# A decoder layer on one core: another order for weight splits, aggregates, differences and rebuildings on VectorE, ScalarE and GpSimd

## The chip, the core and the metric

One core of a Trainium2 chip runs the whole program. Its engines are TensorE (PE, with its weight loads PEld), VectorE (DVE), ScalarE (ACT), GpSimd (POOL) and SyncE (SP), which issues the DMAs. The metric is the device time of one execution in microseconds (us), as the median of several.

## What is computed

One layer of a decoder with its norms behind the residuals, in float32: self attention, attention to a context, and a feed-forward network whose weights are rebuilt from a sign and a mean.

```python
x = _layernorm(x + attn(x, w_qkv, w_o))                 # 8 x 128 rows of 512
x = _layernorm(x + xattn(x, ctx, ctx, Wq, Wk, Wv, Wd))  # 32 heads of 128, 8 groups
def _binary_diff_weight(w, base):
    d = w - base
    return base + jnp.mean(jnp.abs(d)) * jnp.sign(d)
W1, W2, W3 = (_binary_diff_weight(w, m) for w, m in ((w1, m1), (w2, m2), (w3, m3)))
h = jax.nn.silu(x @ W1.T) * (x @ W3.T)                  # 1792 wide
x = _layernorm(x + h @ W2.T)
```

## The kernel before

Every float32 product is made of three matmuls in a rounded format (`split_product`): both operands are split into a rounded part (`_h`, made on ACT) and the rest (`_l`, made on DVE or POOL), and high x high, high x low and low x high are summed in PSUM. So every operand passes two engines before PE can use it. The order of each engine's instructions is written out by hand, one function per engine; semaphores tie the engines together, and each engine runs its list strictly in order.

**Cross attention** runs in 8 groups of heads (g) of 8 batch rows (b); one pair is a unit, s = 8g + b. PE does for each unit `cross_turn` (transposes the probabilities), `cross_out` of the unit before (12 matmuls), `cross_values` (3 matmuls) and `cross_scores` of a later unit. Behind `cross_values(s)` come `attended_round(s)` on ACT (writes aT_h) and `attended_rest(s)` on DVE (aT_l), which `cross_out(s)` needs; ahead of `cross_values(s)` come `probs_round` (pT_h) and `probs_rest` (pT_l). `wd_round` and `wd_rest` split the four weight tiles of a group for `cross_out`. Softmax takes `mask_and_max` on DVE, `exps` on ACT, `inverse_sums` on DVE and `normalise` on POOL. The last group, units 56 to 63 (`last_group` in each engine's list), also does the norm of each batch row: DVE adds `cross_out` to the residual (`cross_add`), takes statistics (`moments_of`: bn_stats, bn_aggr into moments, varep), POOL raises to the power -1/2 (`deviation`), and DVE scales (`layer_norm`). PE then transposes the rows (`turn_rows` into x2T), `x2_round` and `x2_rest` split them. Beside this the first feed-forward weights are rebuilt: `difference` on POOL (w - mean, in place in fw), `sign` on ACT, `rebuild` on DVE (mean + coefficient x sign, into wf), each for (p, m): piece p of the inner width, m = 0, 1, 2 for W1, W3, W2. `w13_round` on ACT and `w13_rest` on POOL split W1 and W3 of piece 0.

**The feed-forward network** goes through 7 pieces (p) of 256, called passes here. In passes 0 and 1 PE does four `gate_up(p, h, c)` and eight `ffn_out(p, h, t)`; `gate` on ACT takes silu, `multiply` on DVE makes the product in its PSUM bank, `hidden_round` and `hidden_rest` split it into hT_h and hT_l. `ffn_add` on DVE adds a bank of `ffn_out` to the residual xs, and `ffn_out` of the next half writes a bank only when that is done (`ffn_added`). From pass 2 on a piece is made with 7 products in place of 8 (`fproduct(p, j, m)`, a scheme with sums of blocks): `fcombine`, `fx_round` and `fx_rest` make the four combined row blocks T1 to T4 once, during passes 0 and 1; for each pass POOL makes the weight sums (`fweight_sums` into ws) and the low parts (`block_low`), ACT the high parts (`block_high`), and `w2_round` on ACT and `w2_rest` on DVE split W2. `add_gate`, `add_up`, `multiply_added` and `gate_added` put a quarter of the hidden values (C11, C22, C21, C12) together from the products. ACT, POOL and DVE prepare pass p + 1 during pass p of PE.

SP's list loads fw and fm of a piece (`f_load`) as soon as the `rebuild` that used the buffer is done.

Of the kernel before, what the change touches and what calls it, by code (L numbers as in the profile page):

```python
# [30 lines left out]
NB = 8  # L31
# [3 lines left out]
NE = 4  # L35
# [31 lines left out]
def decoder_layer(nc, consts_d, x_d, xT_d, ctxT_d, wk_d, wv_d, wqkv_d, wo_d, wq_d, wd_d, fw_d, fm_d, out_d, v_d):  # L67
    with ExitStack() as ctx:
# [245 lines left out]
        T1, T2, T4, T3 = range(4)  # L314
# [247 lines left out]
        def _(pe):  # L562
# [405 lines left out]

            pe.wait_ge(pT_l_ready, 64)
            turn_rows(4, X2_BANK[4], NB + 5, x2T_turned)  # L970
            pe.wait_ge(aT_l_ready, 64)
            turn_rows(5, X2_BANK[5], NB + 6, x2T_turned)

            def gate_up(p, h, c):
                u = 2 * h + c
# [62 lines left out]
            pe.wait_ge(x2T_h_ready, 4)  # L1038
            pe.wait_ge(x2T_l_ready, 4)
            gate_up(0, 0, 0)  # L1040
            pe.wait_ge(cross_added, 64)
            turn_rows(6, X2_BANK[6], NB + 7, x2T_turned)
            turn_rows(7, X2_BANK[7], NB + 8, x2T_turned)
# [29 lines left out]
        def _(act):  # L1073
# [240 lines left out]
            def last_group():  # L1314
                g = NG - 1
                for b in range(NB):
                    s = 8 * g + b
                    if b == 0:
                        attended_round(s - 1)
                    probs_round(s, b)  # L1320
                    if b < 7:
                        exps(A_UNITS + s + 1, (b + 1) % 4)
                    attended_round(s)
                    if b == 0:
                        for e in range(NE):
                            wd_round(g, e, False)
                    if b == 1:
                        v_round(g, 1)
                    if b >= 6:
                        w13_round(b - 6)  # L1330
                    if b in (3, 4, 6):
                        sign(0, {3: 0, 4: 1, 6: 2}[b])
                    if b >= 6:
                        x2_round(2 * (b - 6))
                        x2_round(2 * (b - 6) + 1)

            def w13_round(c):

# [27 lines left out]


            x2_round(4)
            x2_round(5)
            w2_round(0)  # L1370

            def gate(p, u):
# [52 lines left out]
                act.activation(silu[:, u % 2, :], silu[:, u % 2, :], ACT.Silu).then_inc(silu_done, 1)  # L1425

            gate(0, 0)
            x2_round(6)
            x2_round(7)
            whole_round(0, 0)  # L1430
            for b in range(4, NB):
                x2_keep(b)
# [5 lines left out]
            whole_round(0, 2)  # L1438
            w1_round(0)
            w1_round(1)  # L1440
            fx_round(T1)
            gate(0, 3)
            whole_round(0, 3)
            w1_round(2)
            w1_round(3)
            sign(1, 2)
            sign(2, 0)
            sign(2, 1)
# [20 lines left out]
            for p in range(2, NP):  # L1469
                more = p + 1 < NP  # L1470
                fkeep(p, 0, 0)
                fkeep(p, 0, 1)
                sign(p, 2)
                if more:
                    block_high(p + 1, 0)
                gate_added(p, 0, 1)
                if more:
                    block_high(p + 1, 1)
                hidden_round(p, C11, 0, 0, 3)
                fkeep(p, 2, 0)  # L1480
                fkeep(p, 2, 1)
                if more:
                    block_high(p + 1, 2)
                fkeep(p, 3, 0)
                fkeep(p, 3, 1)
                if more:
                    block_high(p + 1, 3)
                w2_round(p)
                gate_added(p, 1, 2)
                if more:  # L1490
                    block_high(p + 1, 4)
                gate_direct(p)
                hidden_round(p, C22, 1, 1, 7)
                if more:
                    block_high(p + 1, 5)
                hidden_round(p, C21, 0, 1, 2)
                gate_added(p, 3, 3)
                hidden_round(p, C12, 1, 0, 3)
                if more:
                    block_high(p + 1, 6)  # L1500
                if p + 2 < NP:
                    sign(p + 2, 0)
                    sign(p + 2, 1)
# [33 lines left out]
        def _(pool):  # L1537
# [184 lines left out]
            def last_group():  # L1722
                for b in range(NB):
                    s = 8 * (NG - 1) + b
                    if b < 7:
                        normalise(A_UNITS + s + 1, (b + 1) % 4)
                    if b >= 2:
                        deviation(NB + b - 2, b - 2)
                    if b >= 6:
                        w13_rest(b - 6)  # L1730
                    if b in (2, 3, 5):
                        difference(0, {2: 0, 3: 1, 5: 2}[b])

# [3 lines left out]
            for g in range(1, NG - 1):  # L1737
                middle_group(g)
            last_group()
            deviation(2 * NB - 2, NB - 2)  # L1740
            deviation(2 * NB - 1, NB - 1)


# [14 lines left out]
            difference(2, 1)  # L1758
            for p in range(2, NP):
                fweight_sums(p)  # L1760
                for j in range(3):
                    block_low(p, j)
                if p + 1 < NP:
                    difference(p + 1, 0)
                block_low(p, 3)
                if p + 1 < NP:
                    difference(p + 1, 1)
                block_low(p, 4)
                block_low(p, 5)
                difference(p, 2)  # L1770
                block_low(p, 6)

# [37 lines left out]
        def _(dve):  # L1810
# [117 lines left out]
                dve.tensor_copy(wq_h[:, e, :, :].rearrange("p k d -> p (k d)"), wq_r[:, e % 2, :])\  # L1928
                   .then_inc(wq_h_ready, 1)

            def moments_of(n, b, i, rows_ready, count):

                dve.wait_ge(rows_ready, count)
                if i == 0:
                    dve.wait_ge(ln_done, LN0 + n)
                dve.memset(gate_mark[:, 4:5], 0.0)
                dve.bn_stats(stats[:, i, :], xs[:, b, :]).then_inc(stats_done, 1)
                dve.wait_ge(stats_done, n + 1)
                dve.memset(gate_mark[:, 4:5], 0.0)
                dve.bn_aggr(moments[:, i, :], stats[:, i, :]).then_inc(moments_done, 1)  # L1940
# [234 lines left out]
            def last_group():  # L2175
                g = NG - 1
                for b in range(NB):
# [5 lines left out]
                        query_add(g, 13)  # L2183
                    if b < 7:
                        inverse_sums(A_UNITS + s + 1, (b + 1) % 4)
                    add_before(g, b)
                    if b >= 1:
                        moments_of(NB + b - 1, b - 1, b - 1, cross_added, s)
                    attended_rest(s)
                    if b < 6:  # L2190
                        next_mask(s, b)
                    if b == 0:
                        for e in range(NE):
                            wd_rest(g, e)
                        dve.wait_ge(co_sum, NCO)
                        dve.tensor_reduce(csum3[:, 0:3], csum[:, :, :].rearrange("p n m -> p m n"), AXX,
                                          ALU.add).then_inc(cototal_ready, 1)
# [2 lines left out]
                    if b == 3:  # L2200
                        dve.wait_ge(cototal_ready, 2)
                        dve.tensor_scalar(coeff[:, :], bank[0][:, 0:3], 1.0 / (INTER * DM), None, ALU.mult)\
                           .then_inc(coeff_ready, 1)
                    if b >= 2:
                        layer_norm(NB + b - 2, b - 2, b - 2)
                    if b in (4, 5):
                        rebuild(0, b - 4)
                    if b >= 6:
                        x2_rest(2 * (b - 6))
                        x2_rest(2 * (b - 6) + 1)  # L2210

            layer_norm(NB - 1, NB - 1, 0)
            for b in range(4, 7):
# [13 lines left out]
            moments_of(2 * NB - 1, NB - 1, NB - 1, cross_added, 64)  # L2227
            x2_rest(4)
            layer_norm(2 * NB - 1, NB - 1, NB - 1)
            x2_rest(5)  # L2230
            rebuild(0, 2)

            def multiply(p, u, up):
# [60 lines left out]
                multiply(p, u, up)  # L2294

            whole_hidden(0, 0)
            x2_rest(6)
            x2_rest(7)
            whole_rest(0, 0)
            w2_rest(0)  # L2300
            rebuild(1, 0)
            whole_hidden(0, 1)
            whole_rest(0, 1)
            rebuild(1, 1)
            fcombine(T1)
            whole_hidden(0, 2)
            whole_rest(0, 2)
            w1_rest(0)
            w1_rest(1)
            fcombine(T3)  # L2310
            whole_hidden(0, 3)
            whole_rest(0, 3)
# [145 lines left out]
```

## Time and profile before

| | us |
|---|---|
| median of 3 runs (987.71 to 988.04) | 987.97 |
| the profiled execution | 986.83 |
| its span, first to last instruction | 985.0 |
| PE busy | 950.3 |
| DVE busy | 659.7 |
| ACT busy | 556.0 |
| POOL busy | 516.5 |

A timeline row reads: start in us, duration in us, engine, line, operation, output<-inputs, shape, count; behind it, in brackets, how long the engine stood idle before and which engine's work ended that. Where rows are merged (x2, x4) the duration runs from the first start to the last end. The last group of cross attention takes 704 to 755 us, pass 0 starts at 755.6, pass 2 at 817.7, pass 3 at 848.9.

### The profile page before, as it was taken

To read this page: it belongs to the slowest core of one execution; us is meant where nothing else is said; L and a number is where in the kernel's file an instruction comes from. 1 tells how busy PE (TensorE), PEld (TensorE's weight loads), DVE (VectorE), ACT (ScalarE), POOL (GpSimd) and SP (SyncE) were. 2 spreads that over 40 slices of the span, in tenths; PEclk is the share of its full clock that TensorE was granted. 3 is DMA by queue.
4 is the path that set the end of the run, shared out by engine and by line. 5 is a ranking of instruction groups with operands and counts; after the bars stand their busy time and mean duration, and the time that the engine had idled before them with its cause. 6 is when DMAs were issued, how large, how long until landed. Compare 5 with 4: busy or idle time off the path is not lost.

```text
span 985.0 us, 15915 instructions
## 1 busy us (share of the span) xinstructions
PE 950.3 (96%) x4686; PEld 756.2 (77%) x4686; DVE 659.7 (67%) x2147; ACT 556.0 (56%) x1693; POOL 516.5 (52%) x501
## 2 busy tenths in 40 slices
PE   7999999999999999999999999999999999999996
PEld 5776666666578888888888888888777788777885
DVE  4656777667744756675747566574788988867657
ACT  4137777676854565464656556465555545545535
POOL 1025555555516656555555655554245678767513
PEclk9999999999999999999999999999999999999998
DMA  6740000000213225142422414242132233222102
GB/s 232 224 140 22 23 23 22 16 19 23 87 38 97 61 80 160 49 140 81 140 81 64 157 49 140 81 140 59 44 137 103 105 128 128 86 87 86 44 1 85
DMA packets 78259, 85.65 MB, mean 87 GB/s; under 512 B 4576, under 2 KB 55904, under 8 KB 78176
## 3 DMA queue, kind: packets, MB, share of 16 engines
q1 hardware_dynamic: 78016, 84.38, 26.5%
q8 instruction: 39, 0.64, 0.3%
q14 instruction: 44, 0.36, 0.1%
q10 hardware_dynamic: 160, 0.26, 0.1%
HBM read 78.34 MB, written 6.29 MB: 86 GB/s over the span
## 4 chain that ended last, share of the span: by engine, by line
PE 78%; DVE 6%; issue 6%; ACT 4%; POOL 3%; DMA 2%; SPq 0%; POOLq 0%; DVEq 0%; ACTq 0%
PE bank L564 15%; PE bank L566 14%; PE bank L565 14%; PE bank L813 5%; PE bank L872 4%; PE bank L875 4%; PE bank L874 4%; PE bank L699 3%; PE bank L1033 2%; PE bank L823 2%; PE bank L1034 2%; PE bank L1035 2%; PE bank L707 2%; PE bank L722 2%; POOL prob L1540 1%
## 5 line engine op out<-in xcount | busy, mean ns | idle before, releaser
L1540 POOL TENSOR_TENSOR prob<-prob,rinv 128x512 f32<-128x512 f32 x128 | 138.5, 1082 | 291.2 <-DVE rinv L1904 291.2
L1138 ACT ACTIVATE prob<-prob,nmax 128x128 f32<-128x128 f32 x512 | 198.6, 395 | 4.2 <-DVE nmax L1896 4.2
L1896 DVE CUSTOM_DVE_ANT_0 prob<-bank,consts 128x128 f32<-128x128 f32 x512 | 117.6, 285 | 36.9 <-issue 36.7
L564 PE MATMUL bank<-wd_h,aT_h 128*128 128x512 f32 x256 | 101.3, 396 | 5.1 <-DVE aT_l L2030 3.2
L2037 DVE TENSOR_TENSOR xs<-bank,xs 128x512 f32<-128x512 f32 x64 | 44.1, 689 | 89.7 <-PE bank L566 89.7
L566 PE MATMUL bank<-wd_h,aT_l 128*128 128x512 f32 x256 | 99.9, 390 | 0.0
L565 PE MATMUL bank<-wd_l,aT_h 128*128 128x512 f32 x256 | 99.9, 390 | 0.0
L1138 ACT ACTIVATION_READ_ACCUMULATOR prob<-prob,nmax 128x1 f32 x512 | 99.3, 194 | 0.0
L1221 ACT ACTIVATE aT_h<-bank 128x512 fp32r<-128x512 f32 x64 | 38.1, 596 | 92.4 <-PE bank L566 90.6
L2030 DVE TENSOR_TENSOR aT_l<-bank,aT_h 128x512 fp32r<-128x512 f32 x64 | 44.0, 688 | 39.0 <-ACT aT_h L1221 36.7
L813 PE MATMUL bank<-kT,qc 128*128 128x128 f32 x512 | 67.4, 275 | 0.0
L699 PE MATMUL bank<-bd,qT 128*128 128x512 f32 x128 | 65.1, 591 | 0.0
L1588 POOL TENSOR_TENSOR cw<-cw,cm 128x384 f32<-128x384 f32 x56 | 61.0, 1089 | 6.2 <-DMA cm<-fm_dram 5.9
L813 PEld LDWEIGHTS bank<-kT,qc 128*128 128x128 f32 x512 | 63.1, 192 | 1.0
L707 PEld LDWEIGHTS bank<-consts,prob 128*128 128x128 f32 x256 | 30.3, 140 | 43.5 <-issue 22.0
L564 PEld LDWEIGHTS bank<-wd_h,aT_h 128*128 128x128 f32 x256 | 48.1, 188 | 17.4 <-DVE aT_l L2030 5.8
L1147 ACT ACTIVATE pT<-bank 128x512 f32<-128x512 f32 x64 | 37.9, 593 | 39.0 <-PE bank L707 21.9
L2253 DVE TENSOR_TENSOR xs<-bank,xs 128x512 f32<-128x512 f32 x56 | 37.6, 687 | 29.9 <-PE bank L566 29.8
L1640 POOL TENSOR_TENSOR fw<-fw,fm 128x1024 f32<-128x1024 f32 x21 | 54.5, 2598 | 5.9 <-DMA fm<-fm_dram 3.5
L566 PEld LDWEIGHTS bank<-wd_h,aT_l 128*128 128x128 f32 x256 | 48.1, 188 | 10.5
L565 PEld LDWEIGHTS bank<-wd_l,aT_h 128*128 128x128 f32 x256 | 48.1, 188 | 9.9
L1886 DVE TENSOR_TENSOR bd<-bank,consts 128x1024 f32<-128x1024 f32 x32 | 38.8, 1216 | 15.6 <-ACT qT L1133 15.6
(213 smaller groups left out, 2718.9 us busy)
## 6 DMA issues: line engine op xcount, KB each, us to landing
cw<-fw_dram SPq DMA_DIRECT2D x56, 192.0 KB, 2.8
cm<-fm_dram SPq DMA_DIRECT2D x56, 192.0 KB, 2.9
fw<-fw_dram SPq DMA_DIRECT2D x21, 512.0 KB, 3.8
fm<-fm_dram SPq DMA_DIRECT2D x21, 512.0 KB, 4.8
wd_r<-wd_dram SPq DMA_DIRECT2D x32, 256.0 KB, 4.8
wraw<-wq_dram SPq DMA_DIRECT2D x12, 512.0 KB, 4.7
v_scratch<-v_st SPq DMA_DIRECT2D x16, 256.0 KB, 3.0
v_r<-v_scratch SPq DMA_DIRECT2D x16, 256.0 KB, 3.2
```

What stands on the lines that cost most here:

```text
L564: pe.matmul(out, lh, rh, start=first, stop=False)
L565: pe.matmul(out, lh, rl, start=False, stop=False)
L566: return pe.matmul(out, ll, rh, start=False, stop=last)
L699: pe.matmul(bank[2 + g % 2][:, :], qT[:, j, :], bd[:, j, bass.ts(g % 2, NE), :], start=True, stop=True).then_inc(scores_ready, 1)
L707: mm = pe.transpose(bank[4 + g % 2][:, bass.ts(e, P)], prob[:, g % 4, e, :], ident)
L813: mm = pe.matmul(bank[1 + b % 2][:, bass.ts(e, P)], qc[:, e, bass.ts(b, P)], kT[:, g, bass.ts(b, P)], start=(e == 0), stop=(e == NE - 1), ...
L1138: a = act.activation(prob[:, i, e, :], prob[:, i, e, :], ACT.Exp, bias=nmax[:, i, e:e + 1], scale=-1.0, accum_out=rsum[:, i, e:e + 1])
L1540: pool.tensor_tensor(prob[:, i], prob[:, i], bcast(rinv[:, i, :], P, True), ALU.mult)\
L1588: pool.tensor_tensor(cw[:, :, :], cw[:, :, :], cm[:, :, :], ALU.subtract).then_inc(co_sub, 1)
L1640: pool.tensor_tensor(fw[:, m, :], fw[:, m, :], fm[:, m, :], ALU.subtract).then_inc(fd_ready[m], 1)
L1896: m = dve.tensor_tensor_reduce(prob[:, i, e, :], score_bank[:, bass.ts(e, P)], cmask, -scale, 3.4e38, ALU.add, ALU.min, nmax[:, i, e:e + 1])
L2037: dve.tensor_tensor(xs[:, b, :], bank[6 + b % 2][:, :], xs[:, b, :], ALU.add)\
```

## The change

No arithmetic is added or taken away; instructions change places.

- Cross group 7, unit 56 (b = 0): ACT and DVE split three of the four weight tiles ahead of aT_h(56) and aT_l(56), the fourth behind; before, all four came behind.
- Units 57 to 63: DVE's `moments_of` is cut in two. bn_stats stays ahead of aT_l, bn_aggr and varep (`aggregate`) go behind it.
- `rebuild(0,1)` moves from unit 61 to unit 63, behind pT_l(63); `sign(0,2)`, the first two `x2_round` and `w13_round(0)` on ACT, and `x2_rest(0)` and `(1)` on DVE move to unit 63 ahead of aT; POOL's `w13_rest` goes behind the group's loop.
- PE transposes row block 5 behind `gate_up(0,0,0)` instead of ahead of it, and ACT and DVE split it there.
- Pass 0: `rebuild(1,0)` behind the second multiply and hidden_rest, `fcombine(T1)` two steps later; `fx_round(T1)` later on ACT.
- Passes 2 on: on ACT `block_high(p+1,4)` and `(p+1,5)` go behind the rounding of C22 and C21; on POOL `difference(p+1,0)` and `(p+1,1)` go one block_low ahead each.

```diff
@@ PE, behind the last group @@
             turn_rows(4, X2_BANK[4], NB + 5, x2T_turned)
-            pe.wait_ge(aT_l_ready, 64)
-            turn_rows(5, X2_BANK[5], NB + 6, x2T_turned)
...
             gate_up(0, 0, 0)
+            pe.wait_ge(aT_l_ready, 64)
+            turn_rows(5, X2_BANK[5], NB + 6, x2T_turned)
@@ ACT, last group @@
+                    if b == 0:
+                        for e in range(3):
+                            wd_round(g, e, False)
+                    if b == 7:
+                        sign(0, 2)
+                        x2_round(0)
+                        x2_round(1)
+                        w13_round(0)
                     attended_round(s)
                     if b == 0:
-                        for e in range(NE):
-                            wd_round(g, e, False)
+                        wd_round(g, 3, False)
...
-                    if b >= 6:
-                        w13_round(b - 6)
-                    if b in (3, 4, 6):
-                        sign(0, {3: 0, 4: 1, 6: 2}[b])
-                    if b >= 6:
-                        x2_round(2 * (b - 6))
-                        x2_round(2 * (b - 6) + 1)
+                    if b in (3, 4):
+                        sign(0, b - 3)
+                    if b == 7:
+                        x2_round(2)
+                        x2_round(3)
+                        w13_round(1)
@@ ACT, passes 2 on @@
                 gate_added(p, 1, 2)
+                gate_direct(p)
+                hidden_round(p, C22, 1, 1, 7)
+                hidden_round(p, C21, 0, 1, 2)
                 if more:
                     block_high(p + 1, 4)
-                gate_direct(p)
-                hidden_round(p, C22, 1, 1, 7)
-                if more:
                     block_high(p + 1, 5)
-                hidden_round(p, C21, 0, 1, 2)
@@ ACT, passes 0 and 1 @@
             x2_round(4)
-            x2_round(5)
             w2_round(0)
...
             gate(0, 0)
-            x2_round(6)
-            x2_round(7)
+            for b in range(5, NB):
+                x2_round(b)
...
-            fx_round(T1)
             gate(0, 3)
...
             w1_round(3)
+            fx_round(T1)
@@ POOL, last group @@
-                    if b >= 6:
-                        w13_rest(b - 6)
...
+            w13_rest(0)
             deviation(2 * NB - 2, NB - 2)
+            w13_rest(1)
             deviation(2 * NB - 1, NB - 1)
@@ POOL, passes 2 on @@
                 fweight_sums(p)
-                for j in range(3):
-                    block_low(p, j)
+                block_low(p, 0)
+                block_low(p, 1)
                 if p + 1 < NP:
                     difference(p + 1, 0)
-                block_low(p, 3)
+                block_low(p, 2)
                 if p + 1 < NP:
                     difference(p + 1, 1)
-                block_low(p, 4)
-                block_low(p, 5)
+                for j in (3, 4, 5):
+                    block_low(p, j)
                 difference(p, 2)
@@ DVE, the helpers @@
+            def stats_of(n, b, i, rows_ready, count):
...
                 dve.bn_stats(stats[:, i, :], xs[:, b, :]).then_inc(stats_done, 1)
+
+            def moments_of(n, b, i, rows_ready, count):
+
+                stats_of(n, b, i, rows_ready, count)
+                aggregate(n, i)
+
+            def aggregate(n, i):
                 dve.wait_ge(stats_done, n + 1)
@@ DVE, last group @@
+                    if b == 0:
+                        for e in range(3):
+                            wd_rest(g, e)
+                    if b == 7:
+                        rebuild(0, 1)
+                        x2_rest(0)
+                        x2_rest(1)
                     add_before(g, b)
                     if b >= 1:
-                        moments_of(NB + b - 1, b - 1, b - 1, cross_added, s)
+                        stats_of(NB + b - 1, b - 1, b - 1, cross_added, s)
                     attended_rest(s)
+                    if b >= 1:
+                        aggregate(NB + b - 1, b - 1)
+                    if b == 0:
+                        wd_rest(g, 3)
...
+                    if b == 7:
+                        x2_rest(2)
+                        x2_rest(3)
                     if b >= 2:
                         layer_norm(NB + b - 2, b - 2, b - 2)
-                    if b in (4, 5):
-                        rebuild(0, b - 4)
-                    if b >= 6:
-                        x2_rest(2 * (b - 6))
-                        x2_rest(2 * (b - 6) + 1)
+                    if b == 4:
+                        rebuild(0, 0)
@@ DVE, pass 0 @@
             whole_hidden(0, 0)
-            x2_rest(6)
-            x2_rest(7)
+            for b in range(5, NB):
+                x2_rest(b)
             whole_rest(0, 0)
             w2_rest(0)
-            rebuild(1, 0)
             whole_hidden(0, 1)
             whole_rest(0, 1)
+            rebuild(1, 0)
             rebuild(1, 1)
-            fcombine(T1)
             whole_hidden(0, 2)
             whole_rest(0, 2)
             w1_rest(0)
             w1_rest(1)
+            fcombine(T1)
             fcombine(T3)
```

The order of DVE in the last group, from layer_norm of unit 61 to the statistics' end of unit 62. pT_l and aT_l are what PE waits for; wf is written by rebuild(0,1), xs<-bank is cross_add. Before:

```order
L1946 TENSOR_SCALAR xs<-xs,moments,rstd 128x512
L2052 SCALAR_TENSOR_TENSOR wf<-fw,coeff,fm 128x1024
L2025 TENSOR_TENSOR pT_l<-bank,pT_h 128x512
L1904 RECIPROCAL rinv<-rsum 128x4
L2037 TENSOR_TENSOR xs<-bank,xs 128x512
L1936 MEMSET gate_mark 128x1
L1937 BN_STATS stats<-xs 128x6
L1939 MEMSET gate_mark 128x1
L1940 BN_AGGR moments<-stats 128x2
L1942 TENSOR_SCALAR varep<-moments 128x1
L2030 TENSOR_TENSOR aT_l<-bank,aT_h 128x512
```

And after, up to the split of the next probabilities and the rebuild behind it:

```order
L1957 TENSOR_SCALAR xs<-xs,moments,rstd 128x512
L2036 TENSOR_TENSOR pT_l<-bank,pT_h 128x512
L1908 RECIPROCAL rinv<-rsum 128x4
L2048 TENSOR_TENSOR xs<-bank,xs 128x512
L1940 MEMSET gate_mark 128x1
L1941 BN_STATS stats<-xs 128x6
L2041 TENSOR_TENSOR aT_l<-bank,aT_h 128x512
L1950 MEMSET gate_mark 128x1
L1951 BN_AGGR moments<-stats 128x2
L1953 TENSOR_SCALAR varep<-moments 128x1
L1957 TENSOR_SCALAR xs<-xs,moments,rstd 128x512
L2036 TENSOR_TENSOR pT_l<-bank,pT_h 128x512
```

The rebuild left the place ahead of pT_l, and aggregate and varep went from ahead of aT_l to behind it; rebuild(0,1) follows on the last row shown.

The order of DVE in pass 0, from the split of the first hidden quarter to the third multiply (bank<-bank,silu); w_l<-wf,w_h of 128x1024 is w2_rest, wf is written by rebuild(1,0) and rebuild(1,1), x2f by fcombine(T1). Before:

```order
L2240 TENSOR_TENSOR hT_l<-bank,hT_h 128x512
L2064 TENSOR_TENSOR w_l<-wf,w_h 128x1024
L2052 SCALAR_TENSOR_TENSOR wf<-fw,coeff,fm 128x1024
L2236 TENSOR_TENSOR bank<-bank,silu 128x512
L2240 TENSOR_TENSOR hT_l<-bank,hT_h 128x512
L2052 SCALAR_TENSOR_TENSOR wf<-fw,coeff,fm 128x1024
L2271 TENSOR_TENSOR x2f<-x2f 128x1024
L2236 TENSOR_TENSOR bank<-bank,silu 128x512
```

And after:

```order
L2259 TENSOR_TENSOR hT_l<-bank,hT_h 128x512
L2075 TENSOR_TENSOR w_l<-wf,w_h 128x1024
L2255 TENSOR_TENSOR bank<-bank,silu 128x512
L2259 TENSOR_TENSOR hT_l<-bank,hT_h 128x512
L2063 SCALAR_TENSOR_TENSOR wf<-fw,coeff,fm 128x1024 x2
L2255 TENSOR_TENSOR bank<-bank,silu 128x512
```

rebuild(1,0) went behind the second multiply and its split, next to rebuild(1,1), and the fcombine left the stretch.

The order of POOL in one of the passes from 2 on, behind the weight sums: w_l is written by block_low, fw by difference. Before:

```order
L1653 TENSOR_TENSOR ws<-wf,ws 128x512
L1657 TENSOR_TENSOR w_l<-wf,w_h 128x512 x2
L1657 TENSOR_TENSOR w_l<-ws,w_h 128x512
L1640 TENSOR_TENSOR fw<-fw,fm 128x1024
L1657 TENSOR_TENSOR w_l<-ws,w_h 128x512
L1640 TENSOR_TENSOR fw<-fw,fm 128x1024
L1657 TENSOR_TENSOR w_l<-ws,w_h 128x512
L1657 TENSOR_TENSOR w_l<-wf,w_h 128x512
```

And after:

```order
L1657 TENSOR_TENSOR ws<-wf,ws 128x512
L1661 TENSOR_TENSOR w_l<-wf,w_h 128x512 x2
L1644 TENSOR_TENSOR fw<-fw,fm 128x1024
L1661 TENSOR_TENSOR w_l<-ws,w_h 128x512
L1644 TENSOR_TENSOR fw<-fw,fm 128x1024
L1661 TENSOR_TENSOR w_l<-ws,w_h 128x512 x2
L1661 TENSOR_TENSOR w_l<-wf,w_h 128x512
```

Each of the two differences of the next piece went ahead of one block_low.

## Rows read from the trace of the kernel before

**Rows 1.** The page, part 1: busy us, share of the span, instructions.

```profile
PE 950.3 (96%) x4686; PEld 756.2 (77%) x4686; DVE 659.7 (67%) x2147; ACT 556.0 (56%) x1693; POOL 516.5 (52%) x501
```

**Rows 2.** Waits of PE, 700 to 985: us in total, times, longest.

```profile
PE bank L564 <- DVE hT_l L2240: 3.3, 4, 0.9
PE bank L564 <- DVE aT_l L2030: 2.4, 5, 0.5
PE bank L564 <- DVE wd_l L2020: 1.6, 1, 1.6
PE bank L564 <- DVE pT_l L2025: 1.3, 2, 0.7
```

**Rows 3.** Timeline of PE, 704 to 875, matmuls behind a wait and two others.

```profile
712.13 0.47 PE L564 MATMUL bank<-wd_h,aT_h 128*128 128x512 f32 x1 [1.63 <-DVE wd_l L2020]
...
743.56 0.50 PE L564 MATMUL bank<-pT_h,vg_h 128*128 128x512 f32 x1 [0.72 <-DVE pT_l L2025]
...
751.98 0.49 PE L564 MATMUL bank<-wd_h,aT_h 128*128 128x512 f32 x1 [0.54 <-DVE aT_l L2030]
...
774.07 0.47 PE L564 MATMUL bank<-x2T_h,w_h 128*128 128x512 f32 x1 [0.90 <-DVE hT_l L2240]
...
820.19 0.40 PE L1035 MATMUL bank<-x2T_h,w_l 128*128 128x512 f32 x1
820.42 0.40 PE L564 MATMUL bank<-w_h,hT_h 128*128 128x512 f32 x1
...
874.49 0.50 PE L564 MATMUL bank<-w_h,hT_h 128*128 128x512 f32 x1 [0.79 <-DVE hT_l L2240]
```

**Rows 4.** Timeline of pass 3, 857 to 872: block_low, difference, w2_rest, block_high.

```profile
857.36 2.55 POOL L1657 TENSOR_TENSOR w_l<-wf,w_h 128x512 fp32r<-128x512 f32 x2
...
866.47 2.40 POOL L1640 TENSOR_TENSOR fw<-fw,fm 128x1024 f32<-128x1024 f32 x1
866.54 3.40 DVE L2064 TENSOR_TENSOR w_l<-wf,w_h 128x1024 fp32r<-128x1024 f32 x1 [0.46 <-ACT w_h L1351]
...
871.12 0.62 ACT L1402 ACTIVATE w_h<-ws 128x512 fp32r<-128x512 f32 x1
```

**Rows 5.** Timeline of DVE in pass 5: w2_rest.

```profile
928.98 1.23 DVE L2064 TENSOR_TENSOR w_l<-wf,w_h 128x1024 fp32r<-128x1024 f32 x1 [0.46 <-ACT w_h L1351]
```

**Rows 6.** Timeline of DVE in the last group, 733 to 752.

```profile
733.29 0.18 DVE L1940 BATCH_NORM_AGGREGATE moments<-stats 128x2 f32<-128x6 f32 x1
...
733.57 0.68 DVE L2030 TENSOR_TENSOR aT_l<-bank,aT_h 128x512 fp32r<-128x512 f32 x1
...
735.02 0.54 DVE L1946 TENSOR_SCALAR xs<-xs,moments,rstd 128x512 f32<-128x512 f32 x1
...
741.63 1.27 DVE L2052 SCALAR_TENSOR_TENSOR wf<-fw,coeff,fm 128x1024 f32<-128x1024 f32 x1
...
745.22 0.68 DVE L2030 TENSOR_TENSOR aT_l<-bank,aT_h 128x512 fp32r<-128x512 f32 x1
745.82 1.51 DVE L1946 TENSOR_SCALAR xs<-xs,moments,rstd 128x512 f32<-128x512 f32 x1
...
751.24 0.69 DVE L2030 TENSOR_TENSOR aT_l<-bank,aT_h 128x512 fp32r<-128x512 f32 x1
```

**Rows 7.** Timeline of DVE in pass 0, 768 to 773.

```profile
768.55 3.41 DVE L2052 SCALAR_TENSOR_TENSOR wf<-fw,coeff,fm 128x1024 f32<-128x1024 f32 x1
...
771.88 0.69 DVE L2236 TENSOR_TENSOR bank<-bank,silu 128x512 f32<-128x512 f32 x1
```

**Rows 8.** Timeline of ACT and DVE, 709 to 714, the weight split.

```profile
709.70 2.18 ACT L1209 ACTIVATE wd_h<-wd_r 128x512 fp32r<-128x512 f32 x4
...
711.30 2.49 DVE L2020 TENSOR_TENSOR wd_l<-wd_r,wd_h 128x512 fp32r<-128x512 f32 x4
```

**Rows 9.** Timeline of DVE, 817 to 822: fx_rest(T3), then four ffn_add.

```profile
817.17 2.33 DVE L2275 TENSOR_TENSOR fx_l<-x2f,fx_h 128x1024 fp32r<-128x1024 f32 x1
819.42 2.47 DVE L2253 TENSOR_TENSOR xs<-bank,xs 128x512 f32<-128x512 f32 x4
```

More of the change, by code:

```diff
@@ L1929, in wq_round @@
                    .then_inc(wq_h_ready, 1)
-            def moments_of(n, b, i, rows_ready, count):
+            def stats_of(n, b, i, rows_ready, count):
                 dve.wait_ge(rows_ready, count)
@@ L2192, in last_group @@
                     if b == 0:
-                        for e in range(NE):
-                            wd_rest(g, e)
                         dve.wait_ge(co_sum, NCO)
@@ L2229, in _ @@
             layer_norm(2 * NB - 1, NB - 1, NB - 1)
-            x2_rest(5)
             rebuild(0, 2)
```

## The prediction

> **What bounds the kernel now.** I read three views, from coarse to fine: the engine shares, the waits of PE in the last 285 us, and the timeline of the engines around each wait. The shares [rows 1] say that PE is the bound: 950 of 985 us busy, the next engine 67%. So an edit on DVE, ACT or POOL can only pay where PE stands waiting for one of them. The waits [rows 2] give all there is to win behind 700 us: 1.6 for a weight split (wd_l), 2.4 in five pieces for aT_l, 1.3 in two for pT_l, 3.3 in four for hT_l, together 8.6 us. The timeline [rows 3] says where they lie. A wait costs more than its idle time: matmuls of a stream start every 0.23 us but last 0.40 [rows 3], so 0.17 of overlap is lost, and the first one after a wait lasts 0.50. I price a wait at its idle time plus 0.27.
>
> One mechanism needs naming first. In pass 3, w2_rest on DVE takes 3.40 us and begins 0.07 after a GpSimd `difference` of 2.40 [rows 4]; in pass 5, where no such difference is left, the same instruction takes 1.23 [rows 5]. 2.33 of the 3.40 are the rest of the difference, so DVE did not share: it stood until GpSimd was done. The other long DVE rows with operands in SBUF fit: a layer_norm of 1.51 beside 0.54 [rows 6], a rebuild of 3.41 beside 1.27 [rows 6, 7]. DVE work that reads a PSUM bank (multiply, ffn_add) shows no such thing.
>
> **The change part by part.** The sum is made on the profiled execution (986.83 us, span 985.0), which is 1.14 under the median of the runs, 987.97; I give the median less the gain.
>
> *wd split, unit 56.* ACT rounds all four tiles after aT_h(56), at 709.70, and DVE splits them in 2.49 us from 711.30 on [rows 8]; cross_out(56) starts at 712.13 after 1.63 of waiting [rows 3]. Now three of the four come while PE is still in cross_out(55), since each tile is free as soon as that has used it. The three splits, 0.62 each [rows 8], then stand ahead of the residual add and aT_l(56) on DVE, and I expect the first to meet a normalise of GpSimd. So aT_l(56) comes some 0.5 later and cross_out(56) near 711.0: **-1.1** (bounds -0.6, if all three run late, and -1.6, the whole wait).
>
> *Aggregates behind aT_l, units 57 to 63.* Ahead of each aT_l stand aggregate and varep, 0.28 us (733.29 to 733.57) [rows 6]. Moved behind, cross_out can start 0.28 sooner in the four units 57 to 60, 1.1 together. But the same DVE work still has to be done before the next pT_l, and twice that is late next: in unit 59, where a v_rest meets a GpSimd difference, and in unit 61, behind rebuild(0,0), which stays. Those give back about 0.75: **-0.35** (0 to -1.1).
>
> *rebuild(0,1) out of unit 61.* It takes 1.27 at 741.63 [rows 6] right ahead of pT_l(62), for which PE waits 0.72 at 743.56 [rows 3]. Without it that wait is gone: 0.72 + 0.27 - 0.14 for what PE then meets anyway, **-0.85** (-0.6 to -1.0).
>
> *End of the group.* The x2_rest pair leaves the place ahead of pT_l(63), so its wait goes; but rebuild(0,1) and the pair now stand between pT_l(63) and aT_l(63), and cross_out(63) waits for that. From aT_l(62) to aT_l(63) DVE took 6.02 us (745.22 to 751.24) [rows 6]. Now: less 1.0 of layer_norm's 1.51, as w13_rest on GpSimd runs later; less some 0.3 that x2_rest waited; plus rebuild's 1.2; that is 5.9. So the gain at pT_l(63) is returned at cross_out(63): **-0.35** with the two parts' overlap (+0.5 to -0.9). On ACT aT_h(63) now stands behind sign(0,2), two x2_rounds and w13_round(0); these end about when cross_values(63) does, so PE covers them; without that cover each us is lost one to one. The transposition of block 5 only changes places with gate_up(0,0,0): 0.
>
> So far -2.65: first feed-forward product.
>
> *Pass 0.* gate_up(0,1,1) waits 0.90 at 774.07 for hT_l(0,1) [rows 3]. multiply(0,1) starts at 771.88 only because rebuild(1,0), 3.41 us from 768.55, is queued ahead of it [rows 7]. With both rebuilds behind, multiply follows its silu some 3 us sooner and hT_l is there about 1 us before PE needs it: **-1.15**, sum -3.8.
>
> *What is late next.* DVE is the busiest helper here, and its own chain is only as far ahead as the end of the last group, about 2.7: the same instructions follow, in another order, against GpSimd instructions that have moved by the same 2.7. That chain ends in fx_rest(T3) and ffn_add(1,0,0), which starts at 819.42 and lasts 0.6 to 0.7 [rows 9]; PE's ffn_out(1,1,0), at 820.42 [rows 3], needs that bank emptied. The slack is 0.3. PE 3.8 ahead meets DVE 2.7 ahead: PE waits there, and 2.7 + 0.3 - 0.1 = 2.9 stays. **+0.9**, sum -2.9. Bounds: nothing given back (0), or all but the 0.3 (+3.5), when DVE meets more GpSimd work than before.
>
> *Passes 2 to 4.* The three other waits for hT_l, 0.8 each (874.49 is one) [rows 3], come from w2_rest behind the difference, and from two block_highs of 0.62 ahead of the silu and the rounding of C21 on ACT [rows 4]. Both are attacked. difference(p+1,1) moves one block_low ahead, and difference(p+1,0) too. In pass 3 the first two block_lows end at 859.9 [rows 4]; 2.4 for the first difference, 1.0 that I expect it to lose to rebuild(3,2), and 1.3 for a block_low put the second at about 864.6 instead of 866.47 and its end near 867, so w2_rest ends near 868.1 to 868.5 instead of 869.94. In pass 5 the same chain with w2_rest of 1.23 left PE no wait. The price of one wait is 0.8 + 0.27, so 3.2 for three; the margin is under 0.8 us, and I take **-3.1** (-1.3, if only ACT's order helps, about 0.4 per pass, an estimate: one of the two 0.62, less what DVE's own order keeps; -3.4 at most). The block_highs now stand ahead of the gate of C12 instead; C12 is needed only a product of the next pass later, which covers them.
>
> Here the Trainium skill, page "SBUF — State Buffer", section "Who interferes with whom", says that VectorE with two SBUF inputs and a GpSimd instruction reading SBUF exclude each other for the whole instruction, whichever started first, and that the loser fully blocks. Rows 4 and 5 agree. By that rule any GpSimd instruction in flight will do: it makes the gain of these passes a matter of which one is running when w2_rest arrives, and if that is still the difference, the sum is rival A's.
>
> Sum: -1.1 - 0.35 - 0.85 - 0.35 - 1.15 + 0.9 - 3.1 = **-6.0**: 980.8 on the profiled execution, **982.0** as median.
>
> **The rivals.**
> A, the collision stays: GpSimd runs up to 1 us later than I reckon, since difference(p+1,0) may itself be held up by rebuild(p,2), and w2_rest still waits 2.3 us. For it: the margin is under 0.8. Against: two differences now lie ahead of a block_low that was between them. Passes 2 to 4 then bring 1.3: 2.9 + 1.3 = 4.2, 983.8.
> B, DVE gains no lead in passes 0 and 1: the same two rebuilds and the three fcombines meet more GpSimd work, and ffn_add(1,0,0) comes when it did. PE keeps 0.3 + 3.1 = 3.4: 984.6. With A too: 0.3 + 1.3 = 1.6, 986.4.
> C, nothing is given back at ffn_add: 2.9 + 0.9 + 3.1 and 0.3 = 7.2: 980.8, or less.
> D, slower. The same place as B, past zero: each further meeting of a DVE instruction with a whole difference in passes 0 and 1 puts ffn_add(1,0,0) 2.4 later, and PE waits one to one. The lead of 2.7 with the slack of 0.3 and the 3.1 behind it are used up by 6.1 / 2.4, so it decides from the third on; with four, +9.6 - 2.7 - 0.3 - 3.1 gives +3.5, 991.5. Five differences lie in that stretch, for it; against it, most were met by DVE before as well, and GpSimd stands idle for a DMA behind the first.
> That the change does not do what it says is out: the orders are written by hand, and the rows of the order show the moves.
>
> **How the numbers follow.** Chances: forecast 0.45, A 0.20, B 0.13, C 0.10, A with B 0.07, D 0.05. The likeliest gives 982.0. For eight in ten the range leaves out D and most of A with B above and the best part of C below: 979.8 to 985.6. Measurement tells 0.2%, 2.0 us, from no change: the forecast, A, B and C are faster by more (0.87 with a point taken off for what I overlook), A with B lies within (0.08), D is slower (0.05).
>
> **What would show it.** Right: cross_out(56) near 711 with a wait under 0.5; no wait for pT_l(62) and (63), but a new one of over 1 us for aT_l(63); none at gate_up(0,1,1); a new wait at ffn_out(1,1,0), for DVE's xs of ffn_add, of about 0.9; w2_rest of pass 3 under 2.2 us and no wait for hT_l in passes 2 to 4. Wrong: w2_rest at 3.4 (A); ffn_add(1,0,0) not 2 us ahead of 819.42 (B, D); waits at gate_up(1,0,1), whose splits come late when both rebuilds do; a wait of PE in a stretch that had none.

## The result, and the profile after

The changed kernel takes **978.71 us** (median of 4 runs, 978.42 to 979.71) against 987.84 for the kernel before on the same chip: ratio 0.9913, 95% interval 0.9896 to 0.9930. The forecast of 982.0 had the sign, but the time lies 1.1 us under the range: 9.1 us gained where 6.0 were forecast.

The page's first part after the change, beside [rows 1]: the span is 8.3 us shorter, PE's busy time only 2.0, so most of the gain is idle time of PE.

```profile
span 976.7 us, 15915 instructions
PE 948.3 (97%) x4686; PEld 756.7 (77%) x4686; DVE 654.1 (67%) x2147; ACT 557.8 (57%) x1693; POOL 519.8 (53%) x501
```

The waits of PE from 690 us to the end (us in total, times, longest). In [rows 2] they come to 8.6 us. Now the waits for hT_l and wd_l are gone, and 2.5 us are left.

```profile
PE bank L564 <- DVE aT_l L2041: 1.5, 2, 1.1
PE bank L564 <- DVE pT_l L2036: 1.0, 2, 0.6
```

The timeline of PE after the change: the four waits that are left (cross_out(56), cross_values(59), cross_values(61), cross_out(63)), then two matmuls without one: ffn_out(1,1,0), and the first of pass 3 that needs hT_l. They answer to [rows 3].

```profile
710.52 0.50 PE L564 MATMUL bank<-wd_h,aT_h 128*128 128x512 f32 x1 [0.41 <-DVE aT_l L2041]
...
724.50 0.50 PE L564 MATMUL bank<-pT_h,vg_h 128*128 128x512 f32 x1 [0.56 <-DVE pT_l L2036]
...
735.46 0.50 PE L564 MATMUL bank<-pT_h,vg_h 128*128 128x512 f32 x1 [0.47 <-DVE pT_l L2036]
...
748.62 0.50 PE L564 MATMUL bank<-wd_h,aT_h 128*128 128x512 f32 x1 [1.08 <-DVE aT_l L2041]
...
815.91 0.39 PE L564 MATMUL bank<-w_h,hT_h 128*128 128x512 f32 x1
...
867.59 0.39 PE L564 MATMUL bank<-w_h,hT_h 128*128 128x512 f32 x1
```

Two executions must be compared from one place, since their starts differ by more than some of the steps. I take the start of cross_values(55), 703.11 before and 702.69 after, ahead of all that was changed. The **lead** of a kernel at a place is how much sooner PE starts there than in the kernel before, both counted from that start. For the changed kernel, step by step:

| step (place where it is read) | forecast | lead gained | lead so far |
|---|---|---|---|
| weight split (cross_out(56)) | 1.1 | 1.19 | 1.19 |
| aggregates (cross_out(61)) | 0.35 | 0.38 | 1.57 |
| rebuild(0,1) out of unit 61 (cross_values(62)) | 0.85 | 0.87 | 2.44 |
| end of the group (gate_up(0,0,1)) | 0.35 | 0.48 | 2.92 |
| pass 0 (first ffn_out of pass 0) | 1.15 | 1.17 | 4.09 |
| late next (ffn_out(1,1,0)) | -0.9 | 0.00 | 4.09 |
| passes 2 to 4 (last matmul) | 3.1 | 3.84 | 7.93 |

The group and pass 0 came as forecast, with the new wait for aT_l(63), 1.08. Two steps did not: nothing was given back at ffn_out(1,1,0), and the three late hT_l were worth 0.74 more.

The rest of the 9.1 is not seen behind that place. With the same code ahead of it, cross_values(55) started at 702.29 to 706.01 in the profiles of this study. One piece of that is a wait for v_st, the staging tile of v, near 33 us: 0.78 in the kernel before, none in the changed one, 2.64 in the run b_first below, up to 2.78 in all. Others lie near 12, 369, 491 and 606 us. Timeline of PE, before and b_first:

```profile
32.81 0.47 PE L564 MATMUL bank<-wv_h,cT_h 128*128 128x512 f32 x1 [0.78 <-DVE v_st L1828]
```

```profile
33.41 0.47 PE L564 MATMUL bank<-wv_h,cT_h 128*128 128x512 f32 x1 [2.64 <-DVE v_st L1828]
```

So the leads below carry the argument; the gains of the medians agree with them to within 1.7 us.

### The profile page after: what moved, and what is told of

Read it like the earlier page. It is cut to its first block, busy times and chain, and to the rows that moved or that the text cites. A ratio compares the mean times of both kernels' runs of the same rounds, so it can differ in the third digit from the quotient of the medians.

```text
span 976.7 us, 15915 instructions
## 1 busy us (share of the span) xinstructions
PE 948.3 (97%) x4686; PEld 756.7 (77%) x4686; DVE 654.1 (67%) x2147; ACT 557.8 (57%) x1693; POOL 519.8 (53%) x501
## 4 chain that ended last, share of the span: by engine, by line
PE 85%; DVE 4%; issue 4%; ACT 3%; POOL 3%; DMA 0%; POOLq 0%; DVEq 0%; ACTq 0%
PE bank L564 17%; PE bank L566 16%; PE bank L565 16%; PE bank L813 5%; PE bank L872 4%; PE bank L875 4%; PE bank L874 4%; PE bank L699 3%; PE bank L1031 3%; PE bank L1033 3%; PE bank L1032 3%; PE bank L823 2%; PE bank L707 2%; PE bank L722 2%; POOL prob L1544 1%
```

## The experiments

Leads of all kernels at five places, in us:

| kernel | cross_out(61) | first ffn_out of pass 0 | ffn_out(1,1,0) | ffn_out(1,1,3) | end | median (before) |
|---|---|---|---|---|---|---|
| changed | 1.57 | 4.09 | 4.09 | 4.11 | 7.93 | 978.71 (987.84) |
| after_again | 1.58 | 4.16 | 4.16 | 4.18 | 8.01 | 980.19 (987.59) |
| a_group | 1.59 | 3.33 | 3.33 | 3.33 | 3.22 | 984.67 (987.32) |
| a_agg | 0.54 | 0.46 | 0.47 | 0.47 | 0.35 | 987.18 (987.59) |
| b_first | 0.06 | 1.28 | 1.28 | 1.30 | 2.13 | 985.71 (987.32) |
| b_reb | 0.07 | 1.29 | 1.29 | 1.31 | 2.14 | 985.94 (987.59) |
| c_late | 0.06 | 0.01 | 0.01 | 0.03 | 3.86 | 983.46 (987.32) |
| c_act | 0.08 | 0.03 | 0.03 | 0.04 | 1.47 | 985.82 (987.74) |
| c_pool | -0.04 | -0.07 | -0.07 | -0.05 | 3.78 | 983.06 (987.74) |
| late_add | 1.58 | 4.17 | 1.36 | -0.36 | 3.47 | 982.59 (987.74) |
| best1 | 2.09 | 4.70 | 4.01 | 3.91 | 7.74 | 979.96 (987.32) |
| best2 | 2.57 | 5.33 | 5.33 | 5.19 | 8.84 | 980.14 (987.74) |
| best2_again | 2.64 | 5.37 | 5.37 | 5.19 | 8.83 | 979.28 (987.59) |

**The three parts alone.** a_group takes all edits of the last group and of row block 5, b_first those of DVE and ACT in passes 0 and 1, c_late those of passes 2 on.

> Before, with the edits of the last cross group alone (and row block 5 behind the first feed-forward product). From the two traces the stages up to there gained 2.95 us, against 2.65 in the prediction. Both theories expect about 2.9 less than before, 984.9, with the waits of 0.90 at gate_up(0,1,1) and of 0.8 three times for hT_l still there. If it is clearly more or less than 2.9, the parts do not add up, and the lead of VectorE over PE at ffn_add(1,0,0) matters.

> Before, with the edits of passes 0 and 1 alone: rebuild(1,0) behind the second multiply, fcombine(T1) and fx_round(T1) later. Theory 1 (VectorE's lead is made in pass 0 itself, because its long SBUF instructions meet less of GpSimd's work): ffn_add(1,0,0) starts 1 us or more sooner than 819.42, PE has no wait at ffn_out(1,1,0), 1.2 less than before, 986.6. Theory 2 (the prediction's: VectorE's chain is only as far ahead as the last group's end, so here not at all): ffn_add(1,0,0) within 0.3 of 819.42, a wait of about 0.85 at ffn_out(1,1,0), 0.3 less than before, 987.5.

> Before, with the edits of passes 2 on alone (block_high later on ScalarE, difference one block_low sooner on GpSimd). Theory 1 (a wait of 0.8 for hT_l costs about 1.3 in all, since the matmuls around it are late or slow as well): 3.8 less than before, 984.0. Theory 2 (the prediction's price, 0.8 and 0.27): 3.1 to 3.2 less, 984.7. Either way w2_rest of passes 2 to 4 under 1.6 us and no wait for hT_l in them.

a_group gained 3.2, with the waits for hT_l still there, the one in pass 0 shorter (0.59). b_first went theory 1's way: ffn_add(1,0,0) started at 817.30, 4.37 sooner behind the same start, and there is no wait at ffn_out(1,1,0). It gained 2.13, more than either theory had: the wait for hT_l in pass 2 went as well, as w2_rest met less of the difference there (2.57 us, not 3.33). c_late gave theory 1's 3.86. The parts sum to 9.2, and together they gave 7.9. Of the 1.3 between, 0.6 lies in pass 2, where b_first and c_late both remove the same wait, and 0.3 in pass 0, where a_group had shortened the wait that b_first removes; the rest are small shifts.

**One instruction of pass 0.** b_reb:

```diff
             w2_rest(0)
-            rebuild(1, 0)
             whole_hidden(0, 1)
             whole_rest(0, 1)
+            rebuild(1, 0)
             rebuild(1, 1)
```

> Before, with rebuild(1,0) behind the second multiply alone. PE: the wait of 0.90 at gate_up(0,1,1) goes, 1.28 less, and nothing later. For VectorE's lead at ffn_add(1,0,0), theory 1 (in the kernel before it stands idle 1.06 for PE at the last multiply but one of pass 1, so behind that its lead is PE's): at fx_rest(T2) 1.0 to 1.3, at ffn_add(1,0,0) 1.0 or more and no wait of PE. Theory 2 (its lead is what its own instructions save): about 0.5, and PE waits 0.6 at ffn_out(1,1,0).

The timeline of DVE in the kernel before: the last multiply but one of pass 1, which stands 1.06 for a silu, then fx_rest of T2 and T4.

```profile
807.65 0.70 DVE L2236 TENSOR_TENSOR bank<-bank,silu 128x512 f32<-128x512 f32 x1 [1.06 <-ACT silu L1376]
...
809.62 5.66 DVE L2275 TENSOR_TENSOR fx_l<-x2f,fx_h 128x1024 fp32r<-128x1024 f32 x2
```

And in b_reb, with fx_rest(T3) and ffn_add(1,0,0) (the start is 2.90 later here, cross_values(55) at 706.01):

```profile
809.26 0.70 DVE L2236 TENSOR_TENSOR bank<-bank,silu 128x512 f32<-128x512 f32 x1 [0.23 <-ACT silu L1376]
...
811.23 3.44 DVE L2275 TENSOR_TENSOR fx_l<-x2f,fx_h 128x1024 fp32r<-128x1024 f32 x2
...
816.67 1.34 DVE L2275 TENSOR_TENSOR fx_l<-x2f,fx_h 128x1024 fp32r<-128x1024 f32 x1
817.94 0.68 DVE L2253 TENSOR_TENSOR xs<-bank,xs 128x512 f32<-128x512 f32 x1
```

At fx_rest(T2) DVE's lead is 809.62 + 2.90 - 811.23 = 1.29, and that is PE's own lead: DVE waits there for a silu of PE's product, so its lead behind that is handed to it by PE. Then three fx_rests meet less of GpSimd's work (3.44 for 5.66, 1.34 for 2.33), and at ffn_add the lead is 819.42 + 2.90 - 817.94 = 4.38. So theory 1 is right, and the pieces can be told apart: DVE's lead is 0.46 ahead of that silu (fx_rest(T1) at 806.72, before 804.28), 1.29 behind it, and 3.1 come from the three fx_rests. This one move is all that the edits of passes 0 and 1 bring; the later fcombine(T1) and fx_round(T1) add nothing to be seen. The expectation missed the 0.8 of pass 2.

**The order of ScalarE and of GpSimd in passes 2 on.** c_act moves the two block_highs, c_pool the differences, as the change's diff shows them.

> Before, with ScalarE's edit of passes 2 on alone (the two block_highs behind the rounding of C22 and C21). The prediction: about 0.4 per pass, 1.2 less, since w2_rest on VectorE keeps its 3.4 us behind the difference. The rival, that the block_highs were the whole delay: no wait for hT_l in passes 2 to 4 and 3.8 less.

> Before, with GpSimd's edit of passes 2 on alone (each of two differences one block_low sooner). If the meeting of w2_rest with the difference is the cause: w2_rest under 1.6 us in passes 2 to 4, waits for hT_l gone or nearly so, 3.4 to 3.8 less than before. If the block_highs are: w2_rest short but the waits stay, less than 1 us gained.

Timeline of pass 3 in c_act: difference, w2_rest, and the matmul that waits for hT_l.

```profile
866.07 2.39 POOL L1639 TENSOR_TENSOR fw<-fw,fm 128x1024 f32<-128x1024 f32 x1
...
866.13 3.41 DVE L2063 TENSOR_TENSOR w_l<-wf,w_h 128x1024 fp32r<-128x1024 f32 x1 [0.46 <-ACT w_h L1351]
...
873.62 0.50 PE L564 MATMUL bank<-w_h,hT_h 128*128 128x512 f32 x1 [0.33 <-DVE hT_l L2239]
```

And in c_pool, where there is no such wait:

```profile
863.30 2.42 POOL L1640 TENSOR_TENSOR fw<-fw,fm 128x1024 f32<-128x1024 f32 x1
...
865.38 1.42 DVE L2064 TENSOR_TENSOR w_l<-wf,w_h 128x1024 fp32r<-128x1024 f32 x1 [0.46 <-ACT w_h L1351]
```

DVE's order is the same in both; only where the difference lies decides between 3.41 and 1.42. GpSimd's edit alone gives 3.8, ScalarE's 1.47 (0.49 per pass), and both together 3.86: ScalarE's brings nothing once the collision is gone. In both runs w2_rest ends 1.08 behind the end of the difference, and alone it takes 1.23 [rows 5], so next to nothing of it was done beside the difference. The Trainium skill, page "SBUF — State Buffer", section "Who interferes with whom", says that a VectorE instruction with two SBUF inputs and a GpSimd instruction that reads SBUF contend, and that the contention is an exclusive lock; the two rows agree.

**Does ffn_out(1,1,0) hang on ffn_add?** late_add puts a rebuild ahead of it:

```diff
             fx_rest(T3)
+            rebuild(3, 0)
             for t in range(4):
                 ffn_add(1, 0, t)
...
-                    rebuild(p + 1, 0)
+                    if p > 2:
+                        rebuild(p + 1, 0)
```

> The changed kernel, with rebuild(3,0) on VectorE ahead of the four ffn_add(1,0,t) in place of behind them: it puts ffn_add(1,0,0) some 2.3 to 3.4 us later. Theory 1 (the prediction's rule holds and only VectorE's lead, 4.5 in place of 2.7 us, was mis-sized): PE waits for xs at ffn_out(1,1,0), and its lead behind that is VectorE's lead there plus 0.2, so it falls from 4.1 to between 1.3 and 2.4, and the kernel is 1.7 to 2.8 slower than the changed one, 980.4 to 981.5. The rival (ffn_out never hangs on ffn_add): no wait, 978.7.

Timeline of DVE and PE in late_add: the rebuild, ffn_add(1,0,0), ffn_out(1,1,0) and a later matmul; then PE by stretches (us, PE busy with instructions, granted clock, DMA share, GB/s).

```profile
814.09 3.40 DVE L2063 SCALAR_TENSOR_TENSOR wf<-fw,coeff,fm 128x1024 f32<-128x1024 f32 x1
817.41 2.47 DVE L2272 TENSOR_TENSOR xs<-bank,xs 128x512 f32<-128x512 f32 x4
...
818.24 0.47 PE L564 MATMUL bank<-w_h,hT_h 128*128 128x512 f32 x1 [2.65 <-DVE xs L2272]
...
819.97 0.63 PE L1031 MATMUL bank<-x2T_h,w_h 128*128 128x512 f32 x1
```

```profile
812.00:815.50 3.50, 3.50 (x16) 1.00 0.00 0
...
819.20:822.50 3.30, 3.30 (x9) 0.53 0.85 304
```

It hangs on it as the prediction said. ffn_add's lead here is 819.42 - 703.11 less 817.41 - 702.29, that is 1.19; PE kept 1.36, or 0.17 more. The end came out worse than expected, 4.46 behind the changed kernel by lead (3.9 by median, on another chip): 2.8 at the wait, and 1.7 behind it, where the granted clock stood near the lower of its two levels and matmuls lasted 0.63.

**The aggregates alone.** a_agg cuts moments_of in two in the kernel before, with nothing else moved.

> Before, with the aggregates of units 57 to 63 behind aT_l alone. The prediction: four cross_outs (57 to 60) start 0.28 sooner each, 0.75 of that goes again at pT_l(59) and pT_l(61), about 0.35 less in all at cross_out(61). The rival (nothing is given back): 1.1 less or more. At the end of the group it can be less, since the waits for pT_l(62), pT_l(63) and aT_l(63) all hang on VectorE, whose work ahead of them has not changed.

a_agg gained 0.54 at cross_out(61), with new waits of 0.57 and 0.46 for pT_l(59) and pT_l(61), and 0.35 at the end. At the four cross_outs 1.6 are gained and at those two places 1.1 given back, the places that the prediction had. Another 0.16 goes in pass 2, where w2_rest took 3.48 in place of 3.33. By the medians it is no difference.

**A faster version.** best1 moves DVE work away from the four waits that are left; best2 adds three edits to it. In DVE's last group and pass 1, against the changed kernel:

```diff
+                    if b in (3, 5):
+                        layer_norm(NB + b - 3, b - 3, b - 3)
                     if b == 0:
-                        for e in range(3):
-                            wd_rest(g, e)
+                        wd_rest(g, 0)
+                        wd_rest(g, 1)
...
                     attended_rest(s)
+                    if b == 7:
+                        layer_norm(NB + 4, 4, 4)
+                        stats_of(NB + b - 1, b - 1, b - 1, cross_added, s)
...
+            for t in range(4):
+                ffn_add(1, 0, t)
             fx_rest(T3)
-            for t in range(4):
-                ffn_add(1, 0, t)
```

The last piece, the fourth split behind the next mask, and rebuild(0,1) ahead of pT_l(63) are best2's.

> The changed kernel, with its four waits that are left attacked on VectorE alone: two of the four weight splits behind aT_l(56) in place of one; the layer_norm ahead of pT_l(59) and of pT_l(61) behind it; the layer_norm ahead of pT_l(63) and the statistics ahead of aT_l(63) behind aT_l(63). The waits are 0.41, 0.56, 0.47 and 1.08. If VectorE's order is what holds PE there, about 2 less than the changed kernel, 976.7. If ScalarE's halves (aT_h, pT_h) hold it as well, under 1 less, 978.

> The version before (best1), with the four ffn_add(1,0,t) ahead of fx_rest(T3), rebuild(0,1) in unit 62 ahead of pT_l(63), and the fourth weight split behind the next mask. In best1 PE was 4.70 ahead of the kernel before at the end of pass 0 and lost 0.69 at ffn_out(1,1,0), where it waited for ffn_add. If that is the whole of it: no wait for xs there, 4.7 to 5.2 ahead at pass 2, and about 1 us faster than the changed kernel behind the same start. If another VectorE instruction takes its place, a wait at the first product with T2 (for the splits of T1 to T4), and no gain.

best1 removed three of the four waits and halved that for aT_l(63) (0.54). It came 0.6 further ahead in pass 0 (4.70) and lost it at the place of the missed step, so it ends no further ahead than the changed kernel, where up to 2 us were expected. Timeline of DVE and PE in best1, ffn_add(1,0,0) and ffn_out(1,1,0):

```profile
815.92 2.47 DVE L2278 TENSOR_TENSOR xs<-bank,xs 128x512 f32<-128x512 f32 x4
...
816.75 0.47 PE L564 MATMUL bank<-w_h,hT_h 128*128 128x512 f32 x1 [0.52 <-DVE xs L2278]
```

ffn_add's lead is 3.84 there, and PE kept 4.01, again 0.17 more. DVE was behind from the end of the group on, where its lead was 2.7 (rebuild(0,2) at 756.74) and not the changed kernel's 3.3. With the four ffn_adds ahead of fx_rest(T3), best2 has no wait there and ends 8.84 ahead. Once more, side by side on one chip:

> The changed kernel once more, beside best2 on one chip. From the start of cross_values(55) it gains 7.9 us on the kernel before; what the runs show beyond or short of that is the wait for v_st at 32 us, ahead of everything that was changed. Expected 979 to 980.

> best2 once more, on the same chip as the changed kernel. From the start of cross_values(55) it was 8.84 ahead of the kernel before, 0.9 more than the changed kernel. Expected 0.9 faster than the changed kernel; the wait for v_st, 0 to 2.6 us from run to run, can hide that.

By lead best2 gains 0.8 to 0.9 more than the changed kernel (8.84 and 8.83 against 7.93 and 8.01). By time it is 979.28 against 980.19, with ratios to before of 0.9918 (0.9904 to 0.9931) and 0.9925 (0.9911 to 0.9938): the intervals overlap, so the difference is shown by the traces and not by the clock.

## Why the prediction was wrong

- **The weight split, the aggregates, rebuild(0,1), the end of the group, pass 0:** forecast 3.8 in sum, measured 4.09, each within 0.13. The places were right too: the wait moved to aT_l(63), and gate_up(0,1,1) lost its wait by one instruction's move (b_reb). That the aggregates came out at 0.38 is in part luck: their cross_outs gained 1.5 where 1.1 was forecast, and the two late pT_l took 1.1 where 0.75 was.
- **The step that failed is "What is late next", +0.9 at ffn_out(1,1,0).** Its rule held: PE keeps what DVE has at ffn_add(1,0,0), and 0.17 more (+0.2 in the prediction), in best1 and in late_add. What was wrong is DVE's lead. "Its own chain is only as far ahead as the end of the last group" gave 2.7, measured 4.52 (814.48 against 819.42, each from its own start), more than the 3.92 that PE needed for its 4.09. The lead at the end of the group was 3.3 already (rebuild(0,2) at 755.32, before 759.07), and from there it is no constant. In pass 0 it grew to 3.76 (ffn_add(0,0,0) at 783.89, before 788.07); there rebuild(1,0) and (1,1) took 3.88 together where before they took 4.85. The last 0.76 come in pass 1. Timeline of DVE in the changed kernel: fx_rest(T1), the last multiply but one, fx_rest of T2 and T4, the ffn_adds.

```profile
800.09 3.41 DVE L2294 TENSOR_TENSOR fx_l<-x2f,fx_h 128x1024 fp32r<-128x1024 f32 x1
803.43 0.69 DVE L2255 TENSOR_TENSOR bank<-bank,silu 128x512 f32<-128x512 f32 x1
...
805.39 4.95 DVE L2294 TENSOR_TENSOR fx_l<-x2f,fx_h 128x1024 fp32r<-128x1024 f32 x2
...
814.48 2.47 DVE L2272 TENSOR_TENSOR xs<-bank,xs 128x512 f32<-128x512 f32 x4
```

fx_rest(T1) takes 1.10 longer than before (2.31 there), but DVE no longer stands 1.06 for the silu behind it, since PE is ahead; and fx_rest(T2) and (T4) take 0.71 less (5.66 before). These lengths come from GpSimd's own edit. The prediction let GpSimd's instructions move by 2.7 in their old order, but its preparation of pass 2 runs beside pass 1, and there too each difference goes one block_low sooner. c_pool, with that edit alone, has the same two rows, and ffn_add(1,0,0) 0.59 sooner:

```profile
804.46 3.42 DVE L2275 TENSOR_TENSOR fx_l<-x2f,fx_h 128x1024 fp32r<-128x1024 f32 x1
...
809.76 4.95 DVE L2275 TENSOR_TENSOR fx_l<-x2f,fx_h 128x1024 fp32r<-128x1024 f32 x2
```

Where GpSimd's order is the old one, DVE still stands for that silu, and PE hands its lead on: 1.29 in b_reb, and 3.33 in a_group (multiply at 806.23 after 0.88 idle, cross_values(55) at 705.02), which has no wait at ffn_out(1,1,0) either. The changed kernel without GpSimd's edit was not run. So rival C, with 0.10, was what happened; the 0.3 that its sum has beyond 3.8 and 3.1 is given no reason there.
- **Passes 2 to 4, -3.1:** the mechanism was right, the size was not, 3.84. w2_rest fell from 3.4 to 1.68, 1.43 and 1.43, the margin of 0.8 was enough, and rival A did not come. But a wait of 0.8 for hT_l costs 1.28, not 1.07. In c_late the lead grew by 0.95 to 0.99 at each wait (the idle time and the lost overlap), by 0.14 to 0.17 in the 24 matmuls behind it, the first of them 0.34 behind its forerunner and some of the next 0.24 and not 0.23, and by 0.07 to 0.19 ahead of it, where the product's first matmuls start late as well. The price left out the last term and was 0.04 to 0.08 short on the other two. In pass 2 the lead reads 0.03, then 0.11, 1.10 and 1.25; three waits made 3.86.

In pass 3 of the changed kernel the margin is seen to be thin, difference and w2_rest still touch by 0.3 us:

```profile
858.71 2.41 POOL L1644 TENSOR_TENSOR fw<-fw,fm 128x1024 f32<-128x1024 f32 x1
...
860.78 1.43 DVE L2075 TENSOR_TENSOR w_l<-wf,w_h 128x1024 fp32r<-128x1024 f32 x1 [0.46 <-ACT w_h L1357]
```

The two misses, 0.9 and 0.74, make 1.64 of the 1.93 between 6.0 and 7.93. With 7.93 the median would have come to 980.0, just inside the range though two terms were off; what put it outside is not seen behind the first edit. Of the 1.2 between 7.93 and 9.1, 0.4 is the earlier start of cross_values(55) in the profiled execution; the other 0.8 is between executions, and no trace shows where. after_again, with the same code on another chip, took 980.19, 7.4 less than before.

## What to carry to other kernels

A helper engine's lead at a late place is not its lead at an early place. Look for the rows between in which it stands idle for the bound engine, since there it can be handed the bound engine's lead, and look at which other edits of the change move the instructions that it meets on the way. A wait of the bound engine is priced by the starts around it, from the last matmul in step to the first in step again, not by its idle time. And compare two traces from a common place just ahead of the first edit, or the spread of the start is taken for an effect.

## What was not expected of the hardware

A long stand of PE can cost more than itself: after 2.65 us idle in late_add, PE's granted clock was 0.53 from 819.2 to 822.5, with matmuls of 0.63 in place of 0.39, and PE lost another 1.7. The same followed the wait of 2.64 for v_st in b_first, here PE by stretches as above:

```profile
25.00:30.50 5.50, 5.50 (x26) 1.00 0.74 199
...
34.50:37.00 2.50, 2.50 (x7) 0.50 0.94 233
```

It also followed one of 2.02 in best2 (matmuls of 0.63 from 35.0 on). But the length of the stand does not decide it alone: behind the longest, 2.78 for v_st in b_reb, the clock stayed at 1.00 and matmuls at 0.39, as it did behind one of 1.80 in a_group and behind the 1.63 of cross_out(56) before. So rival D, priced one to one, could have come out dearer, and in b_first and best2 the late start is in part a slow stretch behind the wait.

And instructions of DVE that came 1.3 us sooner in an unchanged order met other instructions of GpSimd: in b_reb three fx_rests took 4.78 us together where before they took 7.99. Hundredths can decide such a meeting. Before, a block_low began at 809.58, 0.04 ahead of fx_rest(T2), and took 1.29, fx_rest(T2) 2.33; in b_reb fx_rest(T2) began 0.02 ahead of the block_low (811.25) and took 1.22, the block_low 2.35.
